# A four-block graph network on one core: banks that change roles, one operand in PSUM, one stage of exponentials

## The chip, the cores and the metric

The kernel runs on 1 core of one Trainium2 chip. The metric is the device time of one execution in microseconds. The core has a matrix engine (TensorE, PE in the rows; its weight loads are PEld), VectorE (DVE), ScalarE (ACT), GpSimd (POOL) and SyncE (SP), which here only issues transfers. Each engine works through its own list of instructions in order; semaphores order the engines among each other. PSUM holds 8 banks of 128 x 512 float32 that TensorE writes and VectorE and ScalarE read and write; SBUF holds everything else.

## The reference, cut to what matters

128 graphs of 128 nodes with 128 features go through four blocks. Each block normalises its input, applies a ReLU and adds the block's result to the running x:

```
h = relu(layernorm(x));  x = x + L0(h, nodemask, adj, W)     # attention
h = relu(layernorm(x));  x = x + L1(h, adj, W, b, C)         # 8 heads of 16
h = relu(layernorm(x));  x = x + L2(h, adj, nodemask, ...)   # 5 recurrent layers
h = relu(layernorm(x));  x = x + L3(h, adj, weight, bias)    # graph convolution

L0: s = (h W) h^T * adj; masked keys -> -1e30; softmax(s) h
L1: xt = h W[head] + b[head];  xC = xt C[head]^T
    out[head] = tanh((xC xt^T) * adj) xt
L2: A = (adj != 0);  per layer:  agg = A^T (h weight[l])
    r, z = sigmoid(gates of agg and h);  n = tanh(i_n + r * h_n)
    h = (1 - z) * n + z * h
L3: adj (h weight) + bias
```

All data are float32.

## The kernel before, in words

Four graphs form a group; two groups, one in each of two slots (`first`, `second`), form a round, and there are 16 rounds. A slot has its own SBUF tiles and four PSUM banks: G0 and G1 serve the five recurrent layers, C and D serve attention, heads and convolution. While a slot's recurrence works on one group, its banks C and D serve the next, so four chains are under way at a time.

Each engine has a list of stages written out by hand, `one_round(n)`, in which every entry names a stage, a slot, a round (n - 1 to n - 4) and often a layer or part; `pipeline` runs it for n = 0 to 20, the middle ones in a loop. There is no planner at run time: the order on an engine is that of the list, and a stage that waits for a semaphore holds up everything behind it.

The stages that matter below, in the order of the data:

- *Attention.* `inter` copies h W0 to SBUF, `similarities` (PE) writes C, `times_adj` (DVE, L1036) multiplies by adj into SC, `capped` (L1043) takes the minimum with the mask's cap, `maxima` (L1049) the row maxima. `exps` (ACT, L728) runs once for each half of a group, two exponentials each. `turn_e`, `e_t`, `attend`, `add_attention` follow.
- *Heads.* `head_features` (PE, L403) makes the features of four heads at a time with W1, with nodes along the free axis, each head's 16 features twice in 32 rows; `features` (ACT, L744, L746) adds the bias twice, into XT in float32 and into XTS rounded to fp32r; `features_split` (DVE, L1071) turns the second copy of each head in XTS into the remainder. `head_features_c` (PE, L409) multiplies XT by C1 in float32. `features_c` and `features_c_low` make YTH and YTL. `head_features_natural` (PE, L415) computes the same features once more with nodes along the partitions, and `features_natural` (DVE, L1087) adds the bias into XN. Then `scores`, `weigh_scores` (DVE, L1097), `alphas` (ACT tanh, L758), `heads`, `heads_out`, `turn_heads`, `add_heads`.
- *Recurrence.* A float32 product is made of three fp32r ones, from a rounded value and its remainder (HTH and HTL for the state, AGH and AGL for the aggregate, and each weight likewise). In each layer: `aggregate` (PE, L477) into G0; `aggregated` (ACT, L768) and `aggregate_low` (DVE, L1123) make AGH and AGL; the reset gate collects in G1 from `reset_high` (L482, L483), `reset_low` (L492), `reset_input`, `reset_input_low`; `gate_r` (ACT, L772) is its sigmoid into R; `candidate_hidden` into G0, `reset` (DVE, L1129) multiplies it by R in place, `candidate_input` adds to it; `gate_n` (ACT, L782) writes its tanh to R; `update` uses G1 again and `gate_z` (ACT, L777) writes ZG; `mix` (POOL, L932) makes ZH = z * h; `n_share` (DVE, L1136) makes (z - 1) * n in R; `new` (L1149) writes HT = ZH - share, `new_high` (L1143) the same rounded to HTH; `h_low` (POOL, L927) makes HTL. `turn_new` (PE, L358) turns HT into G0, `h_natural` (ACT, L787) copies it to H for the next `aggregate`. `turn_h2` and `h_t` (L763, L764) start a group's recurrence, `add_hidden` ends it.
- *Norms* are `stats`, `means` (DVE), `scales` (POOL) and `normed` (ACT).

Every function of the list for ScalarE needs a table of functions in the engine; the compiler puts an ACT_TABLE_LOAD before one whose table is not the loaded one, and the trace gives it the line of that activation.

SyncE's list holds the loads of the next group (x, adj, and the mask's cap) and the stores:

```
next_cap first n-1; next_cap second n-2; store second n-4; next_adj second n-2
next_x first n-1; next_adj first n-1; store first n-3; next_x second n-1
```

Of the kernel before, what the change touches and what calls it, by code (L numbers as in the profile page):

```python
# [5 lines left out]
F32 = mybir.dt.float32  # L6
# [7 lines left out]
GROUP = 4  # L14
# [16 lines left out]
class Slot:  # L31
# [3 lines left out]
    def __init__(self, n, sb, psum, sem):  # L35
# [25 lines left out]
        self.XN = sb(f"XN{n}", [128, GROUP, HEADS * HEAD + PAD - HEAD])  # L61
# [4 lines left out]
        self.XT = early.rearrange("p (t b) n -> p t b n", t=TILES)  # L66
        self.IT = early[:, 0:GROUP, :]
        softmax = self.SC[:, :, :, :, :, :].rearrange("p u r t c n -> p (u r) (t c) n")
        self.ZRAW = softmax[:, 0]
# [6 lines left out]
        self.NG = self.R  # L76
        self.Q = self.R
# [26 lines left out]
        self.G0, self.G1, self.C, self.D = self.P  # L104
# [70 lines left out]
def build(nc, x, adj, mask, mask_t, w0, w1, w1r, b1, b1r, c1, share, lower, w2t, wiht, whht, bih, bhh, w3, b3, cap_dram, out):  # L175
    ctx = ExitStack()
    with ctx:
# [10 lines left out]
        W1 = sb("W1", [128, TILES, 128])  # L188
        W1R = sb("W1R", [128, HEADS * HEAD])
        B1 = sb("B1", [128, TILES])  # L190
        B1R = sb("B1R", [128, HEADS * HEAD])
        C1 = sb("C1", [128, TILES, 128])
# [32 lines left out]
        s_pad = sem("s_pad")  # L225
# [14 lines left out]
        W2T = flat[1][:, 0:LAYERS, :]  # L240

# [19 lines left out]
        N_WEIGHTS = 16 * 15  # L261
# [5 lines left out]
        HA_NORMS = 3  # L267

# [3 lines left out]
        def _(sp):  # L272
# [54 lines left out]
            def one_round(n):  # L327

                at(next_cap, first, n - 1)
                at(next_cap, second, n - 2)  # L330
                at(store, second, n - 4)
                at(next_adj, second, n - 2)
                at(next_x, first, n - 1)
                at(next_adj, first, n - 1)
                at(store, first, n - 3)
                at(next_x, second, n - 1)
# [6 lines left out]
        def _(pe):  # L343
# [9 lines left out]
            pe.wait_ge(s_pad, SLOTS)  # L353
# [45 lines left out]
            def head_features(S, i, t):  # L399
                if t == 0:  # L400
                    pe.wait_ge(S.s_hat, 2 * i + 2)
                    pe.wait_ge(S.s_adjt, i + 1)
                pe.matmul((S.C if t else S.D)[:, :, :], W1[:, t, :], S.HAT[:, :, :],  # L403
                          start=True, stop=True).then_inc(S.s_xt_ps, 1)

            def head_features_c(S, i, t):

                pe.wait_ge(S.s_xh, TILES * i + t + 1)
                pe.matmul((S.C if t else S.D)[:, :, :], C1[:, t, :], S.XT[:, t, :, :],  # L409
                          start=True, stop=True).then_inc(S.s_yt_ps, 1)  # L410

            def head_features_natural(S, i):
                pe.wait_ge(S.s_yl, TILES * PAIR * i + PAIR)
# [3 lines left out]
                last.then_inc(S.s_xn_ps, 1)  # L417

            def scores(S, i, b):
                if b == 0:  # L420
                    pe.wait_ge(S.s_yl, TILES * PAIR * (i + 1))
                    pe.wait_ge(S.s_xs, TILES * (i + 1))
                    pe.wait_ge(S.s_xn, i + 1)
# [13 lines left out]
            def heads(S, i, k):  # L437
                pe.wait_ge(S.s_alpha, GROUP * i + HALF * (k + 1))
                for b in range(HALF):
                    for t in range(TILES):  # L440
                        for q in range(QUADS):
                            rows = slice(PAD * q, PAD * q + PAD)
                            first_row = HEAD * (QUADS * t + q)
                            last = pe.matmul(S.C[rows, TILES * b + t, :],
                                             S.XN[:, HALF * k + b, first_row:first_row + PAD],
# [17 lines left out]

            def turn_h2(S, i):
                pe.wait_ge(S.s_ha, GROUP * HA_NORMS * (i + 1))
                after(pe, S.s_x3, GROUP * i)
                turn(S.G0, S.HA).then_inc(S.s_h2t_ps, 1)

            def aggregate(S, i, l):
# [6 lines left out]
                for b in range(GROUP):  # L476
                    last = pe.matmul(S.G0[:, b, :], rows[:, b, :], S.A01[:, b, :],  # L477
# [7 lines left out]
            def reset_high(S, i, l):  # L485
# [857 lines left out]
```

## Time and profile before

| | |
|---|---|
| median of 3 runs | 1706.04 us (1705.64 to 1708.17) |
| profiled execution | 1708.75 us |
| its span, first to last instruction | 1706.7 us |
| TensorE / VectorE / ScalarE / GpSimd busy | 91% / 78% / 74% / 40% |
| DMA over the span | 36.02 MB, mean 21 GB/s |

The profile is of one execution. A busy time is the union of the instructions' durations. Matmuls overlap in the pipeline, so a matmul's duration is longer than its step to the next, and a busy TensorE may still have small gaps. In a group's row, "idle before" is what the engine waited just before those instructions, and what ended it.

### The profile page before, as it was taken

To read this page: it belongs to the slowest core of one execution; us is meant where nothing else is said; L and a number is where in the kernel's file an instruction comes from. 1 tells how busy PE (TensorE), PEld (TensorE's weight loads), DVE (VectorE), ACT (ScalarE), POOL (GpSimd) and SP (SyncE) were. 2 spreads that over 40 slices of the span, in tenths; PEclk is the share of its full clock that TensorE was granted. 3 is DMA by queue.
4 is the path that set the end of the run, shared out by engine and by line. 5 is a ranking of instruction groups with operands and counts; after the bars stand their busy time and mean duration, and the time that the engine had idled before them with its cause. 6 is when DMAs were issued, how large, how long until landed. Compare 5 with 4: busy or idle time off the path is not lost.

```text
span 1706.7 us, 30297 instructions
## 1 busy us (share of the span) xinstructions
PE 1548.8 (91%) x10378; PEld 1166.5 (68%) x10378; DVE 1327.4 (78%) x2928; ACT 1267.2 (74%) x2266; POOL 690.5 (40%) x875
## 2 busy tenths in 40 slices
PE   3679999999999999999999999999999999899995
PEld 2356776767777676777767676776767767677764
DVE  3468888778888878888887888878888887887764
ACT  1577787877878787777887778787777878777753
POOL 0133434424354443434445344443434344343443
PEclk7799999999999999999999999999999999999998
DMA  2000000100001010000101010010100001100000
GB/s 79 19 26 1 24 15 19 32 19 20 12 18 31 19 31 14 23 12 18 31 18 31 0 37 12 18 31 18 31 1 25 26 20 32 32 9 12 7 7 13
DMA packets 57961, 36.02 MB, mean 21 GB/s; under 512 B 2976, under 2 KB 53664, under 8 KB 57888
## 3 DMA queue, kind: packets, MB, share of 16 engines
q1 hardware_dynamic: 55728, 33.76, 6.9%
q10 hardware_dynamic: 2160, 1.32, 0.3%
q8 instruction: 42, 0.69, 0.2%
q14 instruction: 31, 0.25, 0.1%
HBM read 26.61 MB, written 8.45 MB: 21 GB/s over the span
## 4 chain that ended last, share of the span: by engine, by line
PE 47%; ACT 31%; DVE 12%; issue 5%; POOL 4%; ACTq 0%; DMA 0%; DVEq 0%; POOLq 0%
PE P L477 6%; PE P L358 5%; ACT L728 4%; ACT SC L758 4%; PE P L432 4%; ACT ZG L777 3%; ACT L777 3%; PE P L482 3%; ACT SC L728 3%; PE P L483 3%; ACT HA L717 3%; ACT R L782 2%; DVE YTL L1080 2%; PE P L388 2%; PE P L415 2%
## 5 line engine op out<-in xcount | busy, mean ns | idle before, releaser
L932 POOL TENSOR_TENSOR ZH<-ZG,HT 128x512 f32<-128x512 f32 x160 | 212.7, 1329 | 469.3 <-ACT ZG L777 468.9
L927 POOL TENSOR_TENSOR HTL<-HT,HTH 128x512 fp32r<-128x512 f32 x160 | 214.2, 1339 | 249.5 <-DVE HTH L1143 155.2
L1136 DVE SCALAR_TENSOR_TENSOR R<-ZG,R 128x512 f32<-128x512 f32 x160 | 148.9, 931 | 118.1 <-ACT R L782 117.9
L482 PE MATMUL P<-HTH,WHHH 128*128 128x512 f32 x480 | 218.2, 455 | 5.1 <-ACT R L772 4.7
L1097 DVE TENSOR_TENSOR SC<-P,ADJT 128x1024 f32<-128x1024 f32 x128 | 156.4, 1222 | 69.2 <-PE P L432 69.2
L483 PE MATMUL P<-HTH,WHHL 128*128 128x512 f32 x480 | 189.8, 395 | 0.0
L772 ACT ACTIVATE R<-P,BRZ 128x512 f32<-128x512 f32 x160 | 110.8, 693 | 80.7 <-PE P L501 79.4
L768 ACT CAST AGH<-P 128x512 fp32r<-128x512 f32 x160 | 94.3, 589 | 88.2 <-PE P L477 88.1
L477 PEld LDWEIGHTS P<-A,H 128*128 128x128 f32 x1024 | 134.8, 200 | 30.9 <-issue 14.8
L1149 DVE TENSOR_TENSOR HT<-ZH,R 128x512 f32<-128x512 f32 x160 | 141.2, 883 | 15.4 <-POOL ZH L932 6.7
L477 PE MATMUL P<-A,H 128*128 128x128 f32 x1024 | 146.4, 289 | 5.1 <-ACT H L787 5.1
L918 POOL TENSOR_TENSOR RSTD<-VE,MINUS_HALF 128x4 f32<-128x4 f32 x128 | 143.4, 1121 | 10.0
L758 ACT ACTIVATE SC<-SC 128x1024 f32<-128x1024 f32 x128 | 134.8, 1053 | 10.2 <-DVE SC L1097 8.7
L1129 DVE SCALAR_TENSOR_TENSOR P<-P,BHH,R 128x512 f32<-128x512 f32 x160 | 120.0, 750 | 24.2 <-ACT R L772 16.2
L913 POOL TENSOR_TENSOR VE<-MV,EPSILON 128x4 f32<-128x4 f32 x128 | 39.5, 309 | 244.8 <-DVE MV L1019 244.6
L1123 DVE TENSOR_TENSOR AGL<-P,AGH 128x512 fp32r<-128x512 f32 x160 | 108.1, 676 | 35.1 <-ACT AGH L768 35.1
L777 ACT ACTIVATE ZG<-P,BRZ 128x512 f32<-128x512 f32 x160 | 109.1, 682 | 31.8 <-PE P L517 31.2
L787 ACT COPY H<-P 128x512 f32<-128x512 f32 x128 | 75.1, 587 | 73.7 <-PE P L358 73.6
L482 PEld LDWEIGHTS P<-HTH,WHHH 128*128 128x128 f32 x480 | 90.5, 189 | 47.2 <-ACT R L772 15.1
L358 PE MATMUL P<-IDENT,HT 128*128 128x128 f32 x640 | 100.2, 279 | 23.3 <-DVE HT L1149 22.9
L717 ACT ACTIVATE HA<-XA,SHIFT,RSTD 128x128 f32<-128x128 f32 x256 | 108.6, 485 | 16.2 <-POOL SHIFT L921 16.2
L782 ACT ACTIVATE R<-P,BIH 128x512 f32<-128x512 f32 x160 | 109.3, 683 | 14.6 <-PE P L526 13.8
(119 smaller groups left out, 4093.3 us busy)
## 6 DMA issues: line engine op xcount, KB each, us to landing
XIN<-in_x SPq DMA_DIRECT2D x32, 256.0 KB, 3.4
ADJ<-in_adj SPq DMA_DIRECT2D x32, 256.0 KB, 2.8
CAP<-cap_dram SPq DMA_DIRECT2D x32, 256.0 KB, 3.7
out<-OUT SPq DMA_DIRECT2D x32, 256.0 KB, 3.2
SC<-in_w2t ACTq DMA_DIRECT2D x1, 320.0 KB, 3.1
SC<-in_wiht ACTq DMA_DIRECT2D x1, 192.0 KB, 3.4
SC<-in_whht ACTq DMA_DIRECT2D x1, 192.0 KB, 4.7
W<-in_w ACTq DMA_DIRECT2D x2, 64.0 KB, 4.7
```

The lines of the kernel that those rows point to most:

```text
L358: last = pe.transpose(bank[:, b, :], src[:, b, :], IDENT[:, :])
L477: last = pe.matmul(S.G0[:, b, :], rows[:, b, :], S.A01[:, b, :], start=True, stop=True)
L482: pe.matmul(bank[:, :, :], WHHH[:, c, :], S.HTH[:, :, :], start=True, stop=False)
L483: pe.matmul(bank[:, :, :], WHHL[:, c, :], S.HTH[:, :, :], start=False, stop=False)
L717: act.activation(dst[:, b, :], src[:, b, :], ACT.Relu, bias=S.SHIFT[:, norm, b:b + 1], scale=S.RSTD[:, norm, b:b + 1])\
L758: act.activation(S.SC[:, b % 2, :, :, :, :], S.SC[:, b % 2, :, :, :, :], ACT.Tanh)\
L777: act.activation(S.ZG[:, :, :], S.G1[:, :, :], ACT.Sigmoid, bias=BRZ[:, 1:2])\
L782: act.activation(S.NG[:, :, :], S.G0[:, :, :], ACT.Tanh, bias=BIH[:, 2:3])\
L927: pool.tensor_tensor(S.HTL[:, :, :], S.HT[:, :, :], S.HTH[:, :, :].bitcast(F32), ALU.subtract).then_inc(S.s_htl, 1)
L932: pool.tensor_tensor(S.ZH[:, :, :], S.ZG[:, :, :], S.HT[:, :, :], ALU.mult)\
L1097: dve.tensor_tensor(heads, banks, S.ADJT[:, b, :].unsqueeze(1).to_broadcast([128, HEADS, 128]), ALU.mult).then_inc(S.s_sc, 1)
L1136: dve.scalar_tensor_tensor(out=S.Q[:, :, :], in0=S.ZG[:, :, :], scalar=1.0, in1=S.NG[:, :, :], op0=ALU.subtract, op1=ALU.mult)\
```

## The change

1. *Recurrence.* `turned(S, l)` is bank l % 2 and `gated(S, l)` the other one. The aggregate, the candidate and its tanh stay in `turned`, the gates and the turned new state use `gated`. `gate_n` writes its tanh in place in PSUM, `n_share` reads it there and writes its product there, and `new` reads that product from PSUM. The SBUF tile R keeps the reset gate alone. `new` now also writes HTH, right behind HT, except in the last layer; `new_high` is gone. `reset_high` and `reset_low` become `reset_hidden`, `reset_input` and `reset_input_low` one `reset_input`, each with its second wait between its matmuls.
2. *Attention.* `times_adj` multiplies in place in PSUM and `capped` reads it there. `exps` is one stage for all four graphs; it waits for both halves' maxima.
3. *Heads.* W1 and B1 are gone. `head_features` is the former natural product; `features_natural` adds the bias and writes every head's 16 features twice; `turn_features` turns that with eight transposes a group; `features` writes XTS once, with a scale of 0 for the first copy and 1 for the second; `features_split` subtracts XTS from the bank. `head_features_c` multiplies XTS, value and remainder together, by C1H and C1L in fp32r.
4. *Lists.* All five lists are new. `add_attention` also waits for `keep_rows` of the slot's group before.

The core of the diff (in the recurrent stages that are not shown, S.G0 becomes `turned(S, l)` and S.G1 `gated(S, l)`):

```
+        def turned(S, l):
+            return S.P[l % 2]
+        def gated(S, l):
+            return S.P[(l + 1) % 2]
...
-            def head_features(S, i, t):
-                if t == 0:
-                    pe.wait_ge(S.s_hat, 2 * i + 2)
-                    pe.wait_ge(S.s_adjt, i + 1)
-                pe.matmul((S.C if t else S.D)[:, :, :], W1[:, t, :], S.HAT[:, :, :], ...)
-            def head_features_c(S, i, t):
-                pe.wait_ge(S.s_xh, TILES * i + t + 1)
-                pe.matmul((S.C if t else S.D)[:, :, :], C1[:, t, :], S.XT[:, t, :, :], ...)
+            def turn_features(S, i, t):
+                pe.wait_ge(S.s_xn, i + 1)
+                for b in range(GROUP):
+                    four = S.XN[:, b, QUADS * t:QUADS * t + QUADS, :, :].rearrange("p h u o -> p (h u o)")
+                    last = pe.transpose((S.C if t else S.D)[:, b, :], four, IDENT[:, :])
+                last.then_inc(S.s_xt_ps, 1)
+            def head_features_c(S, i, t):
+                pe.wait_ge(S.s_xs, TILES * i + t + 1)
+                pe.matmul(bank[:, :, :], C1H[:, t, :], S.XTS[:, t, :, :], start=True, stop=False)
+                pe.matmul(bank[:, :, :], C1L[:, t, :], S.XTS[:, t, :, :], start=False, stop=True)\
...
+            def reset_hidden(S, i, l):
                 pe.wait_ge(S.s_hth, LAYERS * i + l + 1)
-                after(pe, S.s_zg, LAYERS * i + l)
-                hidden_high(S.G1, 0, S)
-            def reset_low(S, i, l):
+                hidden_high(gated(S, l), 0, S)
                 pe.wait_ge(S.s_htl, LAYERS * i + l + 1)
-                pe.matmul(S.G1[:, :, :], WHHH[:, 0, :], S.HTL[:, :, :], start=False, stop=False)
+                pe.matmul(gated(S, l)[:, :, :], WHHH[:, 0, :], S.HTL[:, :, :], start=False, stop=False)
...
-            def exps(S, i, k):
-                act.wait_ge(S.s_nmax, 2 * i + k + 1)
-                for b in range(HALF * k, HALF * k + HALF):
+            def exps(S, i):
+                act.wait_ge(S.s_nmax, 2 * (i + 1))
+                for b in range(GROUP):
...
-                act.activation(S.XT[:, t, :, :], bank[:, :, :], ACT.Identity, bias=B1[:, t:t + 1])
-                act.activation(S.XTS[:, t, :, :], bank[:, :, :], ACT.Identity, bias=B1[:, t:t + 1])
+                act.activation(S.XTS[:, t, :, :], (S.C if t else S.D)[:, :, :], ACT.Identity,
+                               scale=LOWER[:, 0:1]).then_inc(S.s_xh, 1)
...
-                dve.tensor_tensor(S.ZRAW[:, two, :], S.C[:, two, :], S.ADJ[:, two, :], ALU.mult)\
+                dve.tensor_tensor(S.C[:, two, :], S.C[:, two, :], S.ADJ[:, two, :], ALU.mult)\
...
-                dve.scalar_tensor_tensor(out=S.XTS[:, t, :, :], in0=S.XTS[:, t, :, :].bitcast(F32),
-                                         scalar=LOWER[:, 0:1], in1=S.XT[:, t, :, :], ...)
+                dve.tensor_tensor(S.XTS[:, t, :, :], (S.C if t else S.D)[:, :, :],
+                                  S.XTS[:, t, :, :].bitcast(F32), ALU.subtract).then_inc(S.s_xs, 1)
...
-                dve.scalar_tensor_tensor(out=S.Q[:, :, :], in0=S.ZG[:, :, :], scalar=1.0,
-                                         in1=S.NG[:, :, :], op0=ALU.subtract, op1=ALU.mult)\
+                bank = turned(S, l)
+                dve.scalar_tensor_tensor(out=bank[:, :, :], in0=S.ZG[:, :, :], scalar=1.0,
+                                         in1=bank[:, :, :], op0=ALU.subtract, op1=ALU.mult)\
...
-            def new_high(S, i, l):
-                ...
             def new(S, i, l):
+                share = turned(S, l)
+                dve.tensor_tensor(S.HT[:, :, :], S.ZH[:, :, :], share[:, :, :], ALU.subtract)\
+                    .then_inc(S.s_ht, 1)
+                if l < LAYERS - 1:
+                    dve.tensor_tensor(S.HTH[:, :, :], S.ZH[:, :, :], share[:, :, :], ALU.subtract)\
+                        .then_inc(S.s_hth, 1)
...
     # SyncE's list after
+                at(next_x, second, n - 3)
+                at(next_cap, first, n - 2)
+                at(next_x, first, n - 2)
+                at(store, first, n - 4)
+                at(store, second, n - 4)
+                at(next_adj, second, n - 3)
+                at(next_adj, first, n - 2)
+                at(next_cap, second, n - 2)
```

## Rows read from the trace of the kernel before

**Rows 1.** The page, part 1: busy us, share of the span and instructions by engine.

```profile
PE 1548.8 (91%) x10378; PEld 1166.5 (68%) x10378; DVE 1327.4 (78%) x2928; ACT 1267.2 (74%) x2266; POOL 690.5 (40%) x875
```

**Rows 2.** Windows: length; busy us (instructions) of PE, PEld, DVE, ACT, POOL; clock; DMA.

```profile
800.00:1001.40 201.40, 189.67 (x1298) 143.94 (x1297) 164.92 (x365) 158.85 (x285) 86.18 (x108) 0.99 0.08 21
```

**Rows 3.** One line, L763, from 420 to 1442 us: count, durations, first and last start.

```profile
L763 ACT CAST HTH<-P x21: 586/586/589, 427.4 to 1434.5; 128x512 fp32r<-128x512 f32 x21
```

**Rows 4.** The page, part 4: the chain that ended last, by engine.

```profile
PE 47%; ACT 31%; DVE 12%; issue 5%; POOL 4%; ACTq 0%; DMA 0%; DVEq 0%; POOLq 0%
```

**Rows 5.** The chain of waits, whole run, by line.

```profile
by line: PE P L477 5.6%; PE P L358 5.3%; issue 5.1%; ACT L728 4.4%; ACT SC L758 4.4%; PE P L432 3.9%; ACT ZG L777 3.5%; ACT L777 3.2%; PE P L482 3.2%; ACT SC L728 2.8%; PE P L483 2.7%; ACT HA L717 2.6%; ACT R L782 2.5%; DVE YTL L1080 2.4%; 
```

**Rows 6.** The chain of waits, 800 to 901 us, pieces: start, us, what.

```profile
803.39 0.44 PE P L358 x4
...
813.49 1.28 ACT L728
```

**Rows 7.** Groups by line, table loads: count, busy us, mean ns, idle before.

```profile
L728 ACT ACT_TABLE_LOAD x60 | 77.0, 1283 | 1.1
...
L777 ACT ACT_TABLE_LOAD x44 | 56.5, 1283 | 0.8
...
L772 ACT ACT_TABLE_LOAD x17 | 21.8, 1283 | 0.3
```

**Rows 8.** Groups by line, TensorE.

```profile
L483 PE MATMUL P<-HTH,WHHL 128*128 128x512 f32 x480 | 189.8, 395 | 0.0
...
L403 PE MATMUL P<-HAT,W 128*128 128x512 f32 x128 | 67.0, 628 | 0.7 <-ACT HAT L723 0.7
L409 PE MATMUL P<-OT,C 128*128 128x512 f32 x128 | 65.7, 595 | 0.3 <-ACT XTS L746 0.2
```

**Rows 9.** Groups by line, VectorE.

```profile
L1097 DVE TENSOR_TENSOR SC<-P,ADJT 128x1024 f32<-128x1024 f32 x128 | 156.4, 1222 | 69.2 <-PE P L432 69.2
L1136 DVE SCALAR_TENSOR_TENSOR R<-ZG,R 128x512 f32<-128x512 f32 x160 | 148.9, 931 | 118.1 <-ACT R L782 117.9
...
L1149 DVE TENSOR_TENSOR HT<-ZH,R 128x512 f32<-128x512 f32 x160 | 141.2, 883 | 15.4 <-POOL ZH L932 6.7
...
L1129 DVE SCALAR_TENSOR_TENSOR P<-P,BHH,R 128x512 f32<-128x512 f32 x160 | 120.0, 750 | 24.2 <-ACT R L772 16.2 <-PE P L508 8.1
...
L1123 DVE TENSOR_TENSOR AGL<-P,AGH 128x512 fp32r<-128x512 f32 x160 | 108.1, 676 | 35.1 <-ACT AGH L768 35.1
...
L1143 DVE TENSOR_TENSOR HTH<-ZH,R 128x512 fp32r<-128x512 f32 x128 | 87.5, 683 | 1.7
...
L1071 DVE SCALAR_TENSOR_TENSOR XTS<-XTS,LOWER,OT 128x512 fp32r<-128x512 f32 x64 | 70.6, 1120 | 9.5 <-ACT XTS L746 9.5
...
L1087 DVE TENSOR_TENSOR XN<-P,B1R 128x512 f32<-128x512 f32 x32 | 21.6, 674 | 0.0
```

**Rows 10.** Groups by line, ScalarE.

```profile
L782 ACT ACTIVATE R<-P,BIH 128x512 f32<-128x512 f32 x160 | 109.3, 683 | 14.6 <-PE P L526 13.8
...
L744 ACT ACTIVATE OT<-P,B 128x512 f32<-128x512 f32 x64 | 44.0, 688 | 5.9 <-PE P L403 5.5
```

**Rows 11.** Timeline of the drain, 1670 to 1682 us: start, us, what, idle before.

```profile
1670.87 0.68 DVE L1143 TENSOR_TENSOR HTH<-ZH,R 128x512 fp32r<-128x512 f32 x1
...
1671.70 1.28 POOL L927 TENSOR_TENSOR HTL<-HT,HTH 128x512 fp32r<-128x512 f32 x1 [2.09 <-DVE HTH L1143]
...
1672.34 1.16 PE L477 MATMUL P<-A,H 128*128 128x128 f32 x8
...
1678.69 1.27 POOL L932 TENSOR_TENSOR ZH<-ZG,HT 128x512 f32<-128x512 f32 x1 [2.78 <-ACT ZG L777]
1679.34 1.16 DVE L1136 SCALAR_TENSOR_TENSOR R<-ZG,R 128x512 f32<-128x512 f32 x1 [2.31 <-ACT R L782]
```

**Rows 12.** Groups by line, GpSimd.

```profile
L927 POOL TENSOR_TENSOR HTL<-HT,HTH 128x512 fp32r<-128x512 f32 x160 | 214.2, 1339 | 249.5 <-DVE HTH L1143 155.2 <-ACT HT L764 60.0 <-DVE HT L1149 34.3
```

**Rows 13.** The page, part 6, DMA issues: count, KB each, us to landing.

```profile
ADJ<-in_adj SPq DMA_DIRECT2D x32, 256.0 KB, 2.8
```

More of the change, by code:

```diff
@@ L633, in one_round @@
+                at(conv_out, first, n - 4)
                 at(scores, second, n - 3, 1)
[L634 to L641 removed]
                 at(turn_new, second, n - 4, 3)
@@ L643, in one_round @@
                 at(inter, first, n - 2)
+                at(aggregate, second, n - 4, 4)
+                at(similarities, first, n - 2)
+                at(turn_new, first, n - 3, 0)
+                at(heads, second, n - 3, 0)
+                at(reset_hidden, second, n - 4, 4)
+                at(aggregate, first, n - 3, 1)
+                at(scores, second, n - 3, 2)
+                at(reset_hidden, first, n - 3, 1)
+                at(reset_input, second, n - 4, 4)
+                at(turn_e, first, n - 2)
@@ L684, in one_round @@
+                at(turn_ha, second, n - 2, 0)
                 at(conv, second, n - 4)
+                at(aggregate, first, n - 3, 3)
                 at(candidate_input, second, n - 3, 0)
-                at(turn_ha, second, n - 2, 0)
                 at(conv_out, second, n - 4)
-                at(turn_new, first, n - 3, 2)
-                at(reset_high, first, n - 3, 3)
-                at(turn_ha, first, n - 2, 1)
+                at(reset_hidden, first, n - 3, 3)
+                at(scores, first, n - 2, 0)
@@ L691, in one_round @@
+                at(reset_input, first, n - 3, 3)
+                at(candidate_hidden, first, n - 3, 3)
                 at(inter, second, n - 2)
+                at(scores, first, n - 2, 1)
+                at(turn_new, second, n - 3, 0)
+                at(update, first, n - 3, 3)
+                at(similarities, second, n - 2)
+                at(candidate_input, first, n - 3, 3)
+                at(aggregate, second, n - 3, 1)
+                at(reset_hidden, second, n - 3, 1)
+                at(heads, first, n - 2, 0)
@@ new lines, in one_round @@
+                at(reset_input, second, n - 3, 1)
+                at(turn_new, first, n - 3, 3)
+                at(candidate_hidden, second, n - 3, 1)
+                at(scores, first, n - 2, 2)
+                at(turn_e, second, n - 2)
+                at(aggregate, first, n - 3, 4)
+                at(reset_hidden, first, n - 3, 4)
+                at(scores, first, n - 2, 3)
+                at(update, second, n - 3, 1)
+                at(attend, second, n - 2)
+                at(candidate_input, second, n - 3, 1)
@@ L1209, in one_round @@
                 at(means, first, n - 3, 2)
+                at(aggregate_low, second, n - 4, 2)
                 at(n_share, first, n - 4, 4)
@@ L1230, in one_round @@
                 at(weigh_scores, second, n - 3, 0)
-                at(reset, second, n - 4, 3)
+                at(n_share, second, n - 4, 3)
+                at(keep_rows, first, n - 3)
+                at(new, second, n - 4, 3)
+                at(stats, second, n - 2, 0, 1)
                 at(n_share, first, n - 3, 0)
-                at(new_high, first, n - 3, 0)
+                at(result, first, n - 4)
+                at(weigh_scores, second, n - 3, 1)
+                at(inter, first, n - 2)
@@ L1254, in one_round @@
+                at(add_attention, first, n - 2)
+                at(stats, first, n - 2, 1, 0)
+                at(stats, first, n - 2, 1, 1)
+                at(means, first, n - 2, 1)
+                at(n_share, first, n - 3, 1)
+                at(heads_out, second, n - 3, 1)
+                at(new, first, n - 3, 1)
                 at(add_heads, second, n - 3, 0)
-                at(aggregate_low, second, n - 4, 4)
-                at(capped, first, n - 2, 1)
+                at(add_heads, second, n - 3, 1)
```

586 lines of the change are left out of this document (243 added, 343 removed).

## The prediction

> **What bounds the kernel now.** I read the totals by engine first, then a stretch of two steady rounds, then the chain of work that ended last, then single lines.
>
> Totals: TensorE is busy for 91% of the span, VectorE 78%, ScalarE 74%, GpSimd 40% [rows 1]. A mean over stages does not say what a round costs, so take two rounds out of the middle: TensorE is busy for 189.67 of 201.40 us, VectorE for 164.92, ScalarE for 158.85 [rows 2]. TensorE thus shows 5.9 us of idle time a round. The round itself: the conversion of HTH at a group's start runs 21 times from 427.4 to 1434.5 us, alternately for the two slots, so ten rounds take 1007.1 us and one 100.7 [rows 3]. Sixteen rounds are 1611 us; the other 95 are filling and draining.
>
> The chain of waits says how these engines share the bound: 47% of the span lies on TensorE, 31% on ScalarE, 12% on VectorE, 4% on GpSimd [rows 4]. So no engine alone is the limit: four chains (each slot's attention and heads, each slot's recurrence) wait for one another through in-order queues, and TensorE is only the fullest. Of ScalarE's share the table loads are a large part: the lines of the exponentials (L728) and of gate_z (L777), where the chain names no tile, are loads, and they hold 4.4% + 3.2% of the span, 130 us [rows 5]; these two lines loaded for 77.0 + 56.5 = 133.5 us in all [rows 7]. Nearly every load is on the chain.
>
> **Exponentials of a group in one stage.** Before, a group's exponentials come in two halves with sigmoids between, so the tables are switched to and fro twice: 60 + 44 + 17 loads of 1.283 us, and one at the start [rows 7]. With one stage a group there are 32 switches in and 32 out, 64: 58 fewer, 74.4 us. A load costs just its duration: in the chain it takes 1.28 us [rows 6]. At 130/133.5 on the chain that is 72 us, **4.5 us a round**. The cost: the first two exponentials now wait for the maxima of the second half. What covers it is the list, where both halves' products, caps and maxima now stand together ahead of the stage; uncovered, a group's stage is late by three instructions of half the width of new_high, under 3 x 0.68 = 2.0 us, 4 a round. I take nothing.
>
> **Heads' features turned once.** Out go the float32 products with W1 (128 instructions, 67.0 us) and with C1 (128, 65.7 us) [rows 8]: 2.09 + 2.05 us a group. In come eight transposes a group, four of which take 0.44 us on the chain [rows 6], so 0.88, and four fp32r products at the 0.395 us of L483 [rows 8], 1.58. TensorE saves 1.68 us a group, **3.4 a round**. ScalarE loses one of two evictions a tile: 64 times 688 ns [rows 10], 44.0 us, 2.75 a round. VectorE's split becomes a subtraction from PSUM: 64 times (1120 - 676) = 28.4 us less; features_natural writes each head twice, 1024 elements where it wrote 512: between 674 and 1222 ns; I take 1222, the nearest row with 1024 elements from PSUM: 32 times 548 = 17.5 us more [rows 9]. The path from HAT to the scores gets longer by about that instruction and a transpose, some 1.5 us a group; banks C and D hold it, and they are empty between the last turn_heads and the next turn_ha, so I cost it at nothing. Without that slack it is up to 3 us a round.
>
> **Products with one operand in PSUM.** n_share takes 931 ns on average and new 883, against 683 for new_high, which does what new does [rows 9]. The difference is waiting inside the instruction. At the end of the run it stands by itself: GpSimd's mix runs from 1678.69 to 1679.96, n_share starts at 1679.34 and takes 1.16 us [rows 11]. With the share and tanh's result in PSUM, n_share has the form of reset (750) and new that of aggregate_low (676), lines whose operands already come half from PSUM [rows 9]: 160 times 181 = 29.0 us and 160 times 207 = 33.1 us less, and 0.9 less on new_high. times_adj, capped and gate_n change their target or source bank alone; I leave them at their durations (683 ns for gate_n [rows 10]), with 67 ns each way as bounds, the spread between 683 and 750 above: about 1 us a round. VectorE saves 29.0 + 33.1 + 0.9 + 28.4 - 17.5 = 73.9 us, **4.6 a round**.
>
> A rule of the Trainium skill speaks against this edit. By the rows the PSUM form costs nothing for the subtraction (676 against 683) and at most some 60 ns for the product. The Trainium skill (VectorE: DVE Perf Modes, "The TRN2 errata — SBUF-src ops pay a fixed extra latency per instruction") gives VectorE a fixed 58 cycles from SBUF and 120 from PSUM, so it would charge 65 ns for each of 448 moved instructions. By that, an estimate from the page, VectorE would save about 22 us less in all and the forecast would rise by 2 to 3 us. The subtraction's rows do not show the charge, and I go by them.
>
> gate_n now writes PSUM, which no row of ScalarE here does. The Trainium skill (ScalarE: Activation LUTs, "Step-by-step: what each stage is for") calls ScalarE's write to PSUM the faster one; no run here shows it yet, and the sum does without it.
>
> **Banks that change roles, merged stages.** The bank swap only lets the share stay in PSUM until new has read it; the number of matmuls is the same. reset_low joins reset_high, so TensorE now waits for GpSimd's HTL with nothing of its queue put between. In the drain, HTH is done at 1671.55, HTL at 1672.98, and the aggregate that TensorE must do first runs until 1673.50 [rows 11]: that is 0.5 us of cover, and with the first of the two high products (0.4) behind it 0.9. GpSimd's h_low takes 1339 ns and mostly sits waiting for HTH (155.2 us) [rows 12]. I cost it at nothing; the rival below has the cover gone.
>
> **Queues and new lists.** SP: the second slot's adjacency load now stands behind that slot's store, which waits for result near a round's end; the load lands 2.8 us after its issue [rows 13]. Between result and the times_adj that needs it VectorE has seven instructions of 0.68 to 1.22 us [rows 9], about 6 us; two issues and the landing are under 4. Covered; with no cover, at most 4 us a round. add_attention gets a wait for keep_rows, which stands ahead of it in VectorE's own list: nothing. GpSimd's set of instructions is unchanged. At the start two small weight loads go and one bias load grows; two short VectorE instructions are added: within 2 us either way. The order itself I cannot price from rows: at best it takes TensorE's 5.9 idle us, at worst it is the last rival.
>
> **The sum.** What counts of each term is its share of the chain: tables 4.5; TensorE 3.4 x 0.47 = 1.6; ScalarE's evictions 2.75 x 0.31 = 0.85; VectorE 4.6 x 0.12 = 0.55. Together 7.5 us a round if nothing else ends last. But when the chain is eased, others nearly as long take over, in the first place TensorE's own work; if only that counted, the gain would be 3.4. I take the middle, 5.4 us a round: 16 x 5.4 = 86 us. The profiled execution took 1708.75 us, 2.05 of it outside its span; it would take 1622. The median of the runs is 1706.04, 2.7 below, so the forecast is **1620 us**, its own range 1597 to 1643. Late next: TensorE, with 94.8 - 3.4 = 91.4 busy us in a round of 95.3, 96% where it was 94.
>
> **Rivals.**
> *TensorE is the bound already.* The loads and VectorE's waits then only lengthen idle time elsewhere. For: it is busy for 94% of a steady round. Against: over half of the chain is not on it. Gain 3.4 a round: 1706 - 54 = **1652**.
> *The whole chain shrinks and TensorE's gaps close too.* For: nearly all loads are on the chain. Against: in-order lists never close all gaps. Gain between 7.5 and 5.9 + 3.4 = 9.3 a round, 1586 to 1557: say **1575**.
> *The lists give it back*, so that a round stays at 100.7: **1706**, no change. For: in TensorE's list turn_h2 of the next group stands close behind the last turn_new, so a slot's recurrence fills a round and each new wait in it counts. Against: all three busy engines have less to do.
> *Slower: the merged reset_hidden waits for GpSimd.* Ten such stages a round; where two products of the other slot (1.34 us each [rows 12]) stand ahead of it on GpSimd, HTL is 2.7 - 0.9 = 1.8 us late, and everything queued on TensorE behind it, the other slot's recurrence and the scores too, is late with it. From a mean wait of 0.54 us on, ten of them eat the 5.4. If it is so at four stages of ten, that is 7.2 a round against 5.4: 16 x 1.8 = 29 us more, **1735**. For: GpSimd is busy 40% of the time. Against: it waits for HTH far more often than HTH for it.
>
> **Chances.** Forecast 0.47, TensorE-bound 0.24, whole chain 0.15, no change 0.04, slower 0.10. A difference under 0.2%, 3.4 us, could not be told from none. Faster: 0.47 + 0.24 + 0.15 = 0.86; same 0.04; slower 0.10. The range 1565 to 1695 leaves out the low third of the whole-chain case (0.05), no change and slower (0.14), together 0.19.
>
> **What would show it.** Right: 64 table loads or close to it; n_share near 750 and new near 676 with no long ones; TensorE's busy time down by about 50 us; a round near 95 us. Wrong: a round over 99; matmuls of HTL idle for GpSimd by more than 0.5 us each; times_adj waiting for ADJ; many more than 64 loads, if the new order puts a sigmoid among the exponentials; or new and n_share still stretched, which would mean that the waiting was not for GpSimd.

## The result and the profile after

| | before | after |
|---|---|---|
| median of 4 runs each | 1706.77 us (1705.64 to 1708.17) | 1532.00 us (1531.13 to 1532.76) |
| ratio, 95% interval | | 0.8975 (0.8960 to 0.8991) |
| profiled execution, span | 1708.75, 1706.7 us | 1531.13, 1529.0 us |

The time falls by 175 us where 86 were forecast, and lies below the range of 1565 to 1695. The page of after, part 1 (busy us, share of the span, instructions) and the first line of part 4 (the chain that ended last):

```profile
PE 1452.3 (95%) x10506; PEld 1161.5 (76%) x10506; DVE 1236.1 (81%) x2930; ACT 1142.8 (75%) x2142; POOL 647.2 (42%) x873
...
PE 88%; DVE 7%; ACT 2%; issue 2%; POOL 0%; ACTq 0%; DMA 0%; DVEq 0%; POOLq 0%
```

The chain has gone from four engines [rows 4] to one: TensorE holds 88% of it. A window of after (columns as in [rows 2]) over 191 us, a little more than two rounds:

```profile
800.00:991.00 191.00, 189.91 (x1423) 152.93 (x1421) 164.29 (x387) 151.85 (x284) 85.86 (x112) 1.00 0.08 22
```

TensorE shows 1.1 us of idle time in 191, where it showed 11.7 in 201 [rows 2]: 0.5 us a round and 5.9. The start of each group's recurrence, after (count, durations, first and last start), against [rows 3]:

```profile
L743 ACT CAST HTH<-P x21: 577/588/592, 432.6 to 1326.9; 128x512 fp32r<-128x512 f32 x21
```

Ten rounds take 894.3 us: 89.4 each where it was 100.7. That is 11.3 us a round, 181 us in 16; the spans differ by 178. Groups by line, after (busy us, mean ns | idle before, what ended it), against [rows 7 to 10]:

```profile
L1124 DVE SCALAR_TENSOR_TENSOR P<-ZG,P 128x512 f32<-128x512 f32 x160 | 110.5, 691 | 27.2 <-ACT P L763 23.7
...
L1132 DVE TENSOR_TENSOR HT<-ZH,P 128x512 f32<-128x512 f32 x160 | 108.5, 678 | 23.8 <-POOL ZH L909 20.1
L763 ACT ACTIVATE P<-P,BIH 128x512 f32<-128x512 f32 x160 | 106.1, 663 | 38.7 <-PE P L528 36.5
L1135 DVE TENSOR_TENSOR HTH<-ZH,P 128x512 fp32r<-128x512 f32 x128 | 87.1, 680 | 0.0
...
L498 PE MATMUL P<-AGH,VH 128*128 128x512 f32 x160 | 69.5, 434 | 0.0
L494 PE MATMUL P<-HTL,WHHH 128*128 128x512 f32 x160 | 63.6, 397 | 0.0
...
L752 ACT ACT_TABLE_LOAD x31 | 39.8, 1283 | 0.5
L1071 DVE TENSOR_TENSOR XN<-P,B1R 128x1024 f32<-128x1024 f32 x32 | 39.0, 1220 | 15.1 <-PE P L408 15.1
L710 ACT ACT_TABLE_LOAD x30 | 38.5, 1283 | 0.5
L416 PE MATMUL P<-IDENT,XN 128*128 128x128 f32 x256 | 35.0, 281 | 7.4 <-DVE XN L1071 7.4
...
L423 PE MATMUL P<-XTS,C1H 128*128 128x512 f32 x64 | 27.1, 424 | 0.7 <-DVE XTS L1055 0.7
L424 PE MATMUL P<-XTS,C1L 128*128 128x512 f32 x64 | 25.7, 402 | 0.0
```

The table loads are 62, the 61 of these rows and one at the start. n_share takes 691 ns where it took 931, new 678 where it took 883. The same two recurrent products with HTL and AGH, before:

```profile
L492 PE MATMUL P<-HTL,WHHH 128*128 128x512 f32 x160 | 79.2, 495 | 5.0 <-POOL HTL L927 4.8
L496 PE MATMUL P<-AGH,VH 128*128 128x512 f32 x160 | 76.6, 479 | 0.4 <-ACT AGH L768 0.4
```

They are the same matmuls on the same operands, and their durations were 98 and 45 ns longer. What that was worth is told below.

### The profile page after: what moved, and what is told of

Its sections match the earlier page's. It is cut to its first block, busy times and chain, and to the rows that moved or that the text cites. A ratio compares the mean times of both kernels' runs of the same rounds, so it can differ in the third digit from the quotient of the medians.

```text
span 1529.0 us, 30137 instructions
## 1 busy us (share of the span) xinstructions
PE 1452.3 (95%) x10506; PEld 1161.5 (76%) x10506; DVE 1236.1 (81%) x2930; ACT 1142.8 (75%) x2142; POOL 647.2 (42%) x873
## 4 chain that ended last, share of the span: by engine, by line
PE 88%; DVE 7%; ACT 2%; issue 2%; POOL 0%; ACTq 0%; DMA 0%; DVEq 0%; POOLq 0%
PE P L363 9%; PE P L481 9%; PE P L486 8%; PE P L487 7%; PE P L438 6%; PE P L450 4%; PE P L501 3%; PE P L498 3%; PE P L518 2%; PE P L516 2%; PE P L517 2%; PE P L515 2%; PE P L508 2%; PE P L494 2%; PE P L499 2%; PE P L524 2%
## 5 line engine op out<-in xcount | busy, mean ns | idle before, releaser
L909 POOL TENSOR_TENSOR ZH<-ZG,HT 128x512 f32<-128x512 f32 x160 | 205.5, 1284 | 489.4 <-ACT ZG L757 489.3
L904 POOL TENSOR_TENSOR HTL<-HT,HTH 128x512 fp32r<-128x512 f32 x160 | 205.2, 1286 | 222.6 <-DVE HTH L1135 191.5
L481 PEld LDWEIGHTS P<-A,H 128*128 128x128 f32 x1024 | 129.1, 192 | 21.5 <-ACT H L768 12.6
L481 PE MATMUL P<-A,H 128*128 128x128 f32 x1024 | 140.4, 280 | 2.3 <-ACT H L768 2.3
L763 ACT ACTIVATE P<-P,BIH 128x512 f32<-128x512 f32 x160 | 106.1, 663 | 38.7 <-PE P L528 36.5
L895 POOL TENSOR_TENSOR RSTD<-VE,MINUS_HALF 128x4 f32<-128x4 f32 x128 | 129.2, 1009 | 10.0
L1124 DVE SCALAR_TENSOR_TENSOR P<-ZG,P 128x512 f32<-128x512 f32 x160 | 110.5, 691 | 27.2 <-ACT P L763 23.7
L1132 DVE TENSOR_TENSOR HT<-ZH,P 128x512 f32<-128x512 f32 x160 | 108.5, 678 | 23.8 <-POOL ZH L909 20.1
L1062 DVE SCALAR_TENSOR_TENSOR YTL<-P,SHARE,YTH 128x512 fp32r<-128x512 f32 x128 | 88.4, 743 | 23.2 <-ACT YTH L733 23.2
```

The source lines that it names most:

```text
L481: last = pe.matmul(turned(S, l)[:, b, :], rows[:, b, :], S.A01[:, b, :], start=True, stop=True)
L895: pool.tensor_tensor(S.RSTD[:, norm, :], S.VE[:, norm, :], MINUS_HALF[:, :], ALU.pow)\
L904: pool.tensor_tensor(S.HTL[:, :, :], S.HT[:, :, :], S.HTH[:, :, :].bitcast(F32), ALU.subtract).then_inc(S.s_htl, 1)
L909: pool.tensor_tensor(S.ZH[:, :, :], S.ZG[:, :, :], S.HT[:, :, :], ALU.mult)\
L1124: dve.scalar_tensor_tensor(out=bank[:, :, :], in0=S.ZG[:, :, :], scalar=1.0, in1=bank[:, :, :], op0=ALU.subtract, op1=ALU.mult)\
```

## The experiments

The change has four parts: one stage of exponentials, operands in PSUM, features turned once, new lists. Two theories stood at first. **Order:** the new lists bring most of it, the stages little. **Work:** the stages bring it and the lists only fit them. "Against after" is the difference from 1532.0 us. The kernel before, run again beside each group of experiments, took 1705.1 to 1707.6 us.

**The stages of after in the order of before** (SyncE's and GpSimd's lists word for word, the two merged reset stages split again, the turned features in the places of the old ones).

```
-            def reset_hidden(S, i, l):
+            def reset_high(S, i, l):
...
+            def reset_low(S, i, l):
...
+            def reset_input_low(S, i, l):
```

> The stages of the changed kernel in the order of the kernel before (SP and GpSimd lists word for word; reset_hidden and reset_input split in two again as before; exps at the place of the second half; head_features, turn_features and head_features_c on the places of the old features' stages; new at the first of its two old places). Theory 'order' (the new lists close TensorE's waits): most of the gain is gone, 1640 to 1690 us. Theory 'less work' (lighter ScalarE and VectorE give the slack, whatever the order): most of it stays, 1545 to 1590 us.

Measured: 1782.4 us, ratio 1.0434 (1.0416 to 1.0451), far above both ranges. All the cheaper stages, and slower than before. The longest waits of TensorE in it (us in total, times, longest):

```profile
PE P L481 <- ACT H L791: 51.8, 31, 1.8
PE P L416 <- DVE XN L1094: 43.7, 32, 2.2
PE P L499 <- ACT AGH L771: 34.9, 31, 1.8
PE P L363 <- ACT SC L733: 25.7, 16, 4.4
```

The second is the longer path from HAT to the scores, 2.7 us a round: in a list without slack for it, it comes near the 3 us that the prediction gave as its bound.

**The lists alone** (after, with the exponentials in two stages, share and tanh in SBUF and the old features; the swapped banks and merged stages stay). The edits are those of the three runs further below, together.

```
+                at(exps, second, n - 3, 0)
...
+                at(exps, second, n - 3, 1)
...
+                dve.scalar_tensor_tensor(out=S.R[:, :, :], in0=S.ZG[:, :, :], scalar=1.0,
+                                         in1=S.R[:, :, :], op0=ALU.subtract, op1=ALU.mult)\
...
+                pe.matmul((S.C if t else S.D)[:, :, :], W1[:, t, :], S.HAT[:, :, :],
```

> The changed kernel with all three undone at once: operands in SBUF, exponentials in two halves with a sigmoid between, old features. What is left of the change are the lists, the merged stages and the bank swap. 'Order': near 1532 + 33 for TensorE's work and some for the rest, 1570 to 1610 us. 'Less work': 1680 to 1720 us.

Measured: 1761.2 us, ratio 1.0306 (1.0275 to 1.0338), again above both ranges. So the new order with the old stages is slower as well: +55 us. Both theories fall in their simple form: neither the whole order nor the whole set of stages makes the kernel faster by itself. Two of the stages do, as the next three runs show.

**One stage of exponentials, in before.**

```
-            def exps(S, i, k):
-                act.wait_ge(S.s_nmax, 2 * i + k + 1)
-                for b in range(HALF * k, HALF * k + HALF):
+            def exps(S, i):
+                act.wait_ge(S.s_nmax, 2 * (i + 1))
+                for b in range(GROUP):
...
-                at(exps, first, n - 2, 0)
-                at(exps, first, n - 2, 1)
+                at(exps, first, n - 2)
```

> The kernel before with one stage of four exponentials a group, at the place of the second half, nothing else. 'Less work': about 58 loads fewer, all on the chain, 4.5 us a round, 1635 us. 'Order': the old order passes on little of it, 1680 to 1706 us.

Measured: 1669.0 us, ratio 0.9775 (0.9759 to 0.9791): −39 us for 60 loads fewer, 2.4 a round, between the two forecasts.

**Operands in PSUM, in before** (with the swapped banks).

```
-                act.activation(S.NG[:, :, :], S.G0[:, :, :], ACT.Tanh, bias=BIH[:, 2:3])\
+                act.activation(turned(S, l)[:, :, :], turned(S, l)[:, :, :], ACT.Tanh, bias=BIH[:, 2:3])\
...
-                dve.scalar_tensor_tensor(out=S.Q[:, :, :], in0=S.ZG[:, :, :], scalar=1.0,
-                                         in1=S.NG[:, :, :], op0=ALU.subtract, op1=ALU.mult)\
+                dve.scalar_tensor_tensor(out=turned(S, l)[:, :, :], in0=S.ZG[:, :, :], scalar=1.0,
+                                         in1=turned(S, l)[:, :, :], op0=ALU.subtract, op1=ALU.mult)\
```

> The kernel before with the banks that change roles and tanh's result and the share kept in PSUM, old order, old features, two stages of exponentials. 'Less work': VectorE loses some 63 us of waiting inside n_share and new, two steps of every layer's chain, 1650 to 1670 us. 'Order': 1690 to 1706 us.

Measured: 1675.9 us, ratio 0.9814 (0.9798 to 0.9831): −32 us, 2.0 a round, again between the two.

**Both, in before.** The edits of the two above together.

```
+            def exps(S, i):
...
+                act.activation(turned(S, l)[:, :, :], turned(S, l)[:, :, :], ACT.Tanh, bias=BIH[:, 2:3])\
```

> The kernel before, old order and old features, with both e2's one stage of exponentials and e3's operands in PSUM. If the two gains add up (38.6 and 31.7 us): 1634 to 1642 us. If each takes what the other would have given: 1645 to 1669 us. If together they free more, as the new order suggests: under 1625 us.

Measured: 1629.7 us, ratio 0.9554 (0.9538 to 0.9570): −75.5 us, 5 more than the sum of the two (70.3).

The first run, with all the stages of after in the same old order, took 1782.4 us, 153 more than this one. So it is the rest of the stages that does not fit the old order: the turned features in the places of the old ones, and smaller edits such as `new` with HTH right behind HT and times_adj in place. The waits of the first run name the features' XN, but also H and AGH of the recurrence; what each edit costs there was not tested by itself.

**Share and tanh back in SBUF, in after.**

```
-                act.activation(bank[:, :, :], bank[:, :, :], ACT.Tanh, bias=BIH[:, 2:3])\
+                act.activation(S.R[:, :, :], bank[:, :, :], ACT.Tanh, bias=BIH[:, 2:3])\
...
-                share = turned(S, l)
+                share = S.R
```

> The changed kernel with tanh's result and the share back in the SBUF tile R, all else as changed. n_share and new get long again (over 850 ns on average). 'Order' with TensorE full: VectorE has 13 us a round to spare, so 1532 to 1548 us. 'Less work': the 4 us a round come back, 1580 to 1605 us.

Measured: 1585.2 us, ratio 0.9287 (0.9272 to 0.9303); against after +53 us, 3.3 a round. Groups by line:

```profile
L1123 DVE SCALAR_TENSOR_TENSOR R<-ZG,R 128x512 f32<-128x512 f32 x160 | 142.5, 890 | 31.2 <-ACT R L763 26.9
...
L1134 DVE TENSOR_TENSOR HTH<-ZH,R 128x512 fp32r<-128x512 f32 x128 | 103.4, 808 | 0.0
```

n_share and the high subtraction are 199 and 128 ns longer than in after, 48 us in all, and 53 come out at the end. Three others grew as well: mix 1379 ns from 1284, h_low 1311 from 1286, gate_n 690 from 663.

**The same with short GpSimd products.** It tells whether the stretch comes from GpSimd. Past the first round mix and h_low work on the first graph of four alone, so the other three graphs' state isn't computed.

```
-                pool.tensor_tensor(S.HTL[:, :, :], S.HT[:, :, :], S.HTH[:, :, :].bitcast(F32),
+                w = slice(0, GROUP if isinstance(i, int) and i == 0 else 1)
+                pool.tensor_tensor(S.HTL[:, w, :], S.HT[:, w, :], S.HTH[:, w, :].bitcast(F32),
```

> e4 (share and tanh back in SBUF) with GpSimd's two products of each layer, mix and h_low, done for the first graph of a group alone after the first round; the rest of ZH and HTL keeps old values. If VectorE's long instructions wait for GpSimd's to end: n_share and new's second subtraction go back to about 690 ns on average from 890 and 808, and the time to 1525 to 1545 us. If they are long for another reason (two SBUF operands as such): they stay over 800 ns, and the time over 1565 us.

Measured: 1549.0 us, ratio 0.9087 (0.9072 to 0.9102): 36 of the 53 us are back, somewhat less than expected. Part of them may come from GpSimd's products themselves, which others wait for; the durations are the clearer sign. Groups by line:

```profile
L1125 DVE SCALAR_TENSOR_TENSOR R<-ZG,R 128x512 f32<-128x512 f32 x160 | 113.9, 712 | 30.1 <-ACT R L763 26.0
...
L911 POOL TENSOR_TENSOR ZH<-ZG,HT 128x128 f32<-128x128 f32 (+1 forms) x160 | 90.3, 564 | 547.5 <-ACT ZG L757 547.3
```

The same SBUF form takes 712 ns once GpSimd's products are short. The stretch was GpSimd's doing.

**The old features, in after** (W1, B1, float32 C1, two evictions, old split).

```
-                    last = pe.transpose((S.C if t else S.D)[:, b, :], four, IDENT[:, :])
+                pe.matmul((S.C if t else S.D)[:, :, :], W1[:, t, :], S.HAT[:, :, :],
+                          start=True, stop=True).then_inc(S.s_xt_ps, 1)
```

> The changed kernel, its order and waits, with the old arithmetic of the heads' features: W1 in float32 in place of the transposes, C1 in float32, two evictions a tile, the split from SBUF. TensorE gets some 2.0 us a round of matmul steps more (3.13 + 2.62 against 1.75 + 1.94). If TensorE is the bound: at least 2.0 x 16 = 33 us more, 1560 to 1580 us. If not, and only ScalarE's 2.75 us a round count: under 1550 us.

Measured: 1574.6 us, ratio 0.9214 (0.9183 to 0.9244); against after +43 us, 2.7 a round. The page, part 1:

```profile
PE 1495.7 (95%) x10378; PEld 1162.7 (74%) x10378; DVE 1262.7 (80%) x2928; ACT 1181.9 (75%) x2206; POOL 665.5 (42%) x873
```

TensorE is busy for 43.4 us more than in after (1452.3), and 43 come out in the time. ScalarE's 39 us and VectorE's 27 us more need not count beside that.

The lists, with the merged stages and the smaller edits that stay with them (`new` with HTH behind HT, times_adj in place), can now be priced both ways. With the old stages they cost 55 us, the bank swap included. With the one stage and the PSUM operands (the two runs of 1629.7 and 1574.6, which both have the old features) they bring 55. The sign turns on the stages. And the three undone parts add up: 140 (below) + 53 + 43 = 236 us, where the lists alone, with all three undone, stand 229 above after.

**Exponentials in two stages, in after**, a sigmoid between them as in before.

```
-                at(exps, second, n - 3)
+                at(exps, second, n - 3, 0)
                 at(h_natural, first, n - 4, 3)
                 at(gate_r, second, n - 4, 1)
+                at(exps, second, n - 3, 1)
```

> The changed kernel with the exponentials in two halves and a sigmoid between them, so about 64 table loads more (4.1 us of ScalarE a round and a later turn of E). 'Order' with TensorE full: ScalarE has 18 us a round to spare, 1532 to 1550 us. 'Less work': 1595 to 1610 us.

Measured: 1671.9 us, ratio 0.9783 (0.9752 to 0.9815); against after +140 us, 8.7 a round, more than either theory had.

This is the largest part, and two runs split it. **The loads alone:** a sigmoid of one column, read by nobody, among the four exponentials of the one stage.

```
                 for b in range(GROUP):
...
+                    if b == HALF - 1:
+                        act.activation(SPARE[:, :], LOWER[:, :], ACT.Sigmoid)
```

> The changed kernel with one sigmoid of 128x1 elements, into a spare tile, between the second and the third exponential of each group: two table loads a group more (64, 82 us of ScalarE in all), the order and every wait for another engine as changed. Theory 'loads' (the loads themselves made e5 slow): 1610 to 1680 us. Theory 'place' (in e5 the second half stood behind gate_r, which waits for TensorE, and TensorE waited for E): 1535 to 1590 us.

Measured: 1632.3 us, ratio 0.9570 (0.9554 to 0.9586); against after +100 us for 64 loads, 1.57 each where a load lasts 1.28.

**The place alone:** two stages as in the run before it, but the gate between the halves (reset gate of the second slot, layers 1 and 4) is a tanh, which needs no other table than the exponentials (62 loads, as in after); those gates are not the reference's.

```
+                between = S.n == 1 and l in (1, 4)
+                act.activation(S.R[:, :, :], gated(S, l)[:, :, :],
+                               ACT.Tanh if between else ACT.Sigmoid, bias=BRZ[:, 0:1])\
```

> e5 (two halves, the second behind gate_r) with the second slot's reset gates of layers 1 and 4 as tanh in place of sigmoid, which changes their values: the exponentials' table serves them, so there are about as few loads as in the changed kernel, but the second half still stands behind the gate. 'Place': most of e5's loss stays, 1620 to 1672 us. 'Loads': under 1580 us.

Measured: 1571.0 us, ratio 0.9212 (0.9197 to 0.9228); against after +39 us. 100 + 39 is the 140, though the loads are not quite the same: the two stages have 58 more than after, the loads alone 64. Where these are paid is in the waits (TensorE's wait for the exponentials: us in total, times, longest), first before, then after, two stages, loads alone, place alone:

```profile
PE P L358 <- ACT SC L728: 43.1, 16, 3.6
```

```profile
PE P L363 <- ACT SC L710: 3.8, 1, 3.8
```

```profile
PE P L363 <- ACT SC L710: 97.5, 30, 3.5
```

```profile
PE P L364 <- ACT SC L711: 67.5, 32, 6.8
```

```profile
PE P L363 <- ACT SC L710: 34.8, 30, 3.5
```

The waits are 31 us more than after's for the place alone, where 39 were measured; 94 and 64 us more for the two stages and the loads alone, where 140 and 100 were. Most of that rest is the clock. Timeline of ScalarE with two stages, one round:

```profile
834.28 1.28 ACT L710 ACT_TABLE_LOAD   x1
835.58 0.40 ACT L710 ACTIVATE SC<-SC,NMAX 128x128 f32<-128x128 f32 x1
...
837.23 1.28 ACT L752 ACT_TABLE_LOAD   x1
838.52 0.69 ACT L752 ACTIVATE R<-P,BRZ 128x512 f32<-128x512 f32 x1
839.23 1.28 ACT L710 ACT_TABLE_LOAD   x1
840.52 0.40 ACT L710 ACTIVATE SC<-SC,NMAX 128x128 f32<-128x128 f32 x1
```

and of TensorE, the same kernel (in brackets the idle time before it):

```profile
837.68 0.28 PE L438 MATMUL P<-YTL,XTS 64*128 64x256 f32 x2
841.46 1.12 PE L363 MATMUL P<-IDENT,SC 128*128 128x128 f32 x4 [3.50 <-ACT SC L710]
```

and its windows (columns as in [rows 2]; the clock is the third number from the end):

```profile
839.00:840.00 1.00, 0.00 (x0) 0.00 (x0) 0.90 (x2) 0.98 (x2) 0.00 (x0) 1.00 0.00 0
840.00:841.30 1.30, 0.00 (x0) 0.00 (x0) 0.08 (x1) 1.29 (x5) 0.00 (x0) 0.74 0.00 0
841.30:847.50 6.20, 6.04 (x25) 4.98 (x26) 0.92 (x2) 2.23 (x5) 0.00 (x0) 0.50 0.00 0
847.50:850.00 2.50, 2.50 (x16) 2.18 (x16) 1.76 (x5) 1.97 (x2) 0.00 (x0) 1.00 0.00 0
```

TensorE does nothing for 3.5 us, the granted clock falls to its lower level, and the next 6 us of matmuls run at half speed. This comes once in each of the six rounds between 450 and 1050 us; the 6.04 busy us at 0.50 hold 3.0 us of full-speed work lost a round, 48 in 16. With the loads alone it takes 1.7 a round, 27 in 16; with the place alone the clock stays at 1.00. Waits and clock together make 142, 91 and 31 us, for 140, 100 and 39 measured.

Before had the same, milder: after its wait of 2.6 us, in one round of two, windows of before:

```profile
764.00:765.00 1.00, 0.82 (x8) 0.65 (x10) 0.92 (x1) 0.72 (x4) 0.38 (x1) 1.00 0.00 0
765.00:767.00 2.00, 2.00 (x16) 1.86 (x15) 1.44 (x2) 0.47 (x1) 0.00 (x0) 0.66 0.00 0
767.00:769.00 2.00, 2.00 (x11) 1.97 (x10) 1.16 (x3) 1.54 (x2) 0.00 (x0) 0.50 0.00 0
```

That is 1.7 us every second round, 14 us in the whole run; after loses none between 450 and 1050 us. It is also part of why the lists alone are slow: their waits for the exponentials are these, and the clock takes 16.8 us there between 450 and 1050 us, in ten falls; the two longest waits are

```profile
PE P L363 <- ACT SC L708: 97.4, 30, 3.5
PE P L363 <- DVE HT L1131: 21.5, 36, 2.8
```

turn_e needs all four exponentials of its group. In the order of before it waits for them in one slot only (16 waits); in the new order, with old stages, in both (30 waits), each time for a second half that stands behind a sigmoid and two loads.

**More work on TensorE, in after:** the features' transposes twice.

```
-                for b in range(GROUP):
+                for b in 2 * list(range(GROUP)):
```

> The changed kernel with the eight transposes of the heads' features done twice a group, the same result: 1.75 us a round more of TensorE, nothing more elsewhere. If TensorE is the bound: 28 us more, 1555 to 1565 us. If another engine or a chain of waits is: 1532 to 1540 us.

Measured: 1555.5 us, ratio 0.9106 (0.9077 to 0.9135); against after +23.5 us. Group by line:

```profile
L416 PE MATMUL P<-IDENT,XN 128*128 128x128 f32 x512 | 64.4, 281 | 7.3 <-DVE XN L1071 7.3
```

Of 29.4 us more in this group (64.4 against 35.0) 80% come out at the end: after is bound by TensorE.

## Why the prediction was wrong, step by step

The direction was right and nearly all durations were; the time was not. In us a round:

| step | predicted | measured |
|---|---|---|
| tables, one stage | 4.5 | 8.7 in the new order (loads 6.3, place 2.4); 2.4 in the old |
| features | 2.5 of TensorE and ScalarE | 2.7 in the new order |
| operands in PSUM | 0.5 | 3.3 in the new order; 2.0 in the old |
| lists | not priced, 5.9 at best | −55 us or +55 us in all, by the stages |
| all | 5.4, at most 9.3 | 11.3 |

*"What counts of each term is its share of the chain"* is the step that failed first. The weighted terms make 7.5 us a round; undone one by one in after, tables, features and operands cost 8.7, 2.7 and 3.3, and the lists with the old stages take back 3.4 (55 us). VectorE held 12% of the chain [rows 4], so 3.9 us a round of shorter n_share and new were worth 0.5. Undone in after, they cost 3.3, with 3.0 of longer instructions: all of it came out at the end, though after's chain has 7% on VectorE. That they lie on each layer's path, ten times a round, is the likely reason, beside mix and h_low, which grew with them; it was not tested by itself. A share of the chain says which engine ended last on one path, not what a shorter instruction moves: the tables were rated at 0.97 by the same rule, and were worth half their own time in the old order (39 us for 60 loads, 77 us) and more than all of it in the new one (100 us for 64 loads, 82 us). No term of the sum held the matmuls that ran at the lower clock behind such waits.

*"Gain between 7.5 and 5.9 + 3.4"* was the upper bound, and it was no bound. It took TensorE's busy time, 94.8 us a round, as work that only the features would cut. Of the 11.3 us gained, shown idle time gave 5.4 and busy time 5.9. Durations of groups do not say where, since matmuls overlap. So count of each matmul only the part in which no earlier one still runs, by the profile's modelled ends, over six steady rounds: these parts add up to the busy time. The features go from 7.0 to 3.8 us a round, 3.2 less; the other 2.7 come from matmuls that nobody changed, in small pieces. The largest are aggregate, the first of the high products, the natural features, attend and HTL's (L492, now L494), some 0.5 each; AGH's (L496, now L498) went 0.4 the other way. The lower clock before was 0.85 us a round, part of it in these pieces. HTL's matmul shows why its duration misleads. In the old order with both stages eased (the run of 1629.7 us), where the clock is at 1.00 from 450 to 1350 us:

```profile
711.12 1.02 PE L413 MATMUL P<-OT,C 128*128 128x512 f32 x2
711.58 0.80 PE L496 MATMUL P<-HTL,WHHH 128*128 128x512 f32 x1
...
787.88 0.39 PE L487 MATMUL P<-HTH,WHHL 128*128 128x512 f32 x1
788.11 0.39 PE L496 MATMUL P<-HTL,WHHH 128*128 128x512 f32 x1
```

Behind the float32 product (L413) it reads 0.80 us, behind a high product 0.39; yet it ends 0.24 us after the matmul before it ends in the first case, and 0.23 in the second. In after it always stands behind a high product. So an order changes what a matmul adds to the busy time, mostly by less than what its duration shows.

*"I take the middle"* between TensorE's 3.4 and the chain's 7.5 had no row behind it. The chain's sum, 7.5, was nearer, and the truth was above both.

*Features, TensorE 3.4 × 0.47.* TensorE's saving was right, 3.2 for 3.4 by the count above. That the total came near, 2.5 for 2.7, was luck: in the new order TensorE's work counts at 0.8 or more, not at 0.47, and ScalarE's evictions then need not count.

*Exponentials wait for the second half's maxima: nothing.* Right; ScalarE waited for them 8.1 us in the whole run, 7.1 of it once. *Loads:* 64 forecast, 62 found. *"A load costs just its duration"* holds for the load itself (1.283 us); at the end it cost 1.57 in this order, with the waits and the clock behind it, and 0.64 in the old one.

*Operands in PSUM: durations.* n_share 691 (750 assumed), new 678 (676), split 683 (676), features_natural 1220 (1222). The rule that would have charged 65 ns for each, the Trainium skill (VectorE: DVE Perf Modes, "The TRN2 errata — SBUF-src ops pay a fixed extra latency per instruction"), is not borne out by these rows: 680 ns for the high subtraction from PSUM, 683 from SBUF. (448 times 65 ns is 29 us; the prediction's 22 does not follow from it.) gate_n writes PSUM in 663 ns where it took 683 to SBUF [rows 10], 20 ns less. The Trainium skill (ScalarE: Activation LUTs, "Step-by-step: what each stage is for"), which calls ScalarE's write to PSUM the faster one, has the sign right.

*Longer path from HAT to the scores: nothing, up to 3.* Right in both: 7.4 us in the whole run of after, 43.7 with the old order. *Merged reset_hidden:* right; TensorE sits idle 0.0 us before HTL's products. *SP's order, keep_rows:* no wait for ADJ or CAP among TensorE's or VectorE's.

*Rivals.* TensorE-bound (1652) is what after is, but not what before was, and its price held only the features. The whole chain (1575) was the nearest. The lists giving it back (1706) is seen where the old stages are kept: 1761. The merged reset_hidden (1735) did not happen.

Open: which entries of the lists turn the sign. The runs tell whole lists and whole stages apart, not single entries; with the old stages the waits name turn_e behind the second half of the exponentials, in both slots, as the largest.

## What to carry to other kernels

Where several engines hold the chain and every engine works in order, price a shorter stage by what waits behind it, not by its engine's share of the chain, and don't take a matmul engine's busy time as its floor: here it fell by 2.7 us a round in matmuls that were not changed. A hand-written order fits the stages that it was written for; compare orders and stages in all four pairings before one of them is called useless. A wait on TensorE can be paid twice, in its own length and in matmuls at the lower clock behind it.

## What the runs showed of the hardware

- The clock: of the two waits of a round with two stages, the one of 3.50 us at 841.46 was followed by the lower level (1.2 GHz), the one of 2.97 us that ended at 893.21 was not; with the loads alone one of 2.23 us, at 826.45, was. In before, waits of 2.63 us were followed by it in one round of two. The length of the wait alone does not tell them apart.
- VectorE and GpSimd: a VectorE instruction with both operands in SBUF, beside a GpSimd product, is held until that ends (890 ns on average, 712 when GpSimd's products are short); with one in PSUM it is not (691). In the run with the share back in SBUF, the 84 of 160 n_share that started during a GpSimd product took 1075 ns on average, each ending some 0.55 us after it, and the other 76 took 687. In after, 83 of 160 start during one too, and take 692. This agrees with the Trainium skill (SBUF — State Buffer, "Who interferes with whom"), by which two SBUF inputs contend with GpSimd's reads and one does not. GpSimd's own products gained too: 1286 ns for h_low, from 1339 [rows 12].
